# Rests of a three-way bf16 split made on TensorE, stack rows ordered feature first, and maximum blocks in twos in the chunk loop

**Trace summary.** How to read it: one execution, slowest core, us unless ns; L and a number is a source line. 1 busy time by engine, 2 the same in 40 slices (tenths; PEclk the granted TensorE clock), 3 DMA queues, 4 the chain that set the end, 5 groups by cost and what they waited for, 6 DMA issues and landing times.

```text
span 645.2 us, 8521 instructions
## 1 busy us (share of the span) xinstructions
PE 581.9 (90%) x2978; PEld 231.5 (36%) x2978; DVE 475.8 (74%) x948; ACT 383.9 (60%) x521; POOL 130.2 (20%) x119
## 2 busy tenths in 40 slices
PE   3886775699799999999999999999999999999996
PEld 2563431256443333333333333333333333322221
DVE  7896777979567878787877787887787788788100
ACT  1653323212257766667776667777767676766895
POOL 6564216277300000000000000000000000067630
PEclk9876775789899999999999999999999999999999
DMA  5199815991100000000273000015710000011240
GB/s 141 49 142 231 271 49 184 156 165 56 28 8 20 15 15 13 17 17 10 60 121 63 14 13 22 13 26 80 117 31 16 17 13 16 11 39 49 51 115 17
DMA packets 44154, 40.17 MB, mean 62 GB/s; under 512 B 6384, under 2 KB 36208, under 8 KB 44112
## 3 DMA queue, kind: packets, MB, share of 16 engines
q1 hardware_dynamic: 40432, 35.30, 26.1%
q0 software_dynamic: 2048, 4.23, 2.6%
q10 hardware_dynamic: 1632, 0.10, 0.2%
HBM read 23.35 MB, written 16.07 MB: 61 GB/s over the span
## 4 chain that ended last, share of the span: by engine, by line
PE 67%; DVE 13%; issue 6%; POOL 5%; ACT 4%; DMA 3%; SPq 1%; ACTq 0%; POOLq 0%
PE PS L971 17%; PE PS L816 17%; PE PS L958 14%; DVE MXP L624 7%; PE PS L928 6%; POOL slot_x L433 5%; PE PS L923 4%; DMA split_scr<-U 2%; PE PS L845 2%; ACT U L547 2%; PE PS L933 1%; PE PS L943 1%; ACT KS L509 1%; PE PS L891 1%; DVE U L677 1%
## 5 line engine op out<-in xcount | busy, mean ns | idle before, releaser
L624 DVE TENSOR_REDUCE MXP<-PS 128x1 f32<-128x512 f32 x512 | 330.0, 686 | 104.3 <-PE PS L816 102.8
L547 ACT ACTIVATE U<-PS 128x1024 f32<-128x1024 f32 x256 | 252.8, 1022 | 66.1 <-PE PS L958 66.0
L816 PE MATMUL PS<-KS,QS 96*128 96x512 bf16 x512 | 192.2, 396 | 31.1 <-DVE MXP L624 27.4
L958 PE MATMUL PS<-QS,KS 99*128 99x512 bf16 x512 | 151.0, 379 | 1.5 <-ACT U L547 0.9
L971 PE MATMUL PS<-U 128*32 128x512 f32 x1024 | 136.4, 605 | 0.4 <-ACT U L547 0.4
L816 PEld LDWEIGHTS PS<-KS,QS 96*128 96x128 bf16 x512 | 49.1, 98 | 180.1 <-DVE MXP L624 156.9
L442 POOL COPY U<-VALL 128x544 f32 (+1 forms) x8 | 5.3, 664 | 386.7 <-PE PS L971 386.6
L958 PEld LDWEIGHTS PS<-QS,KS 99*128 99x128 bf16 x512 | 47.5, 98 | 61.3 <-ACT U L547 20.5
L928 PE MATMUL PS<-WGU,U 128*128 x82 | 45.7, 640 | 0.0
L971 PEld LDWEIGHTS PS<-U 128*32 128x32 f32 x1024 | 20.1, 108 | 47.5 <-issue 41.6
L569 ACT ACTIVATE U<-PS 128x512 f32<-128x512 f32 x16 | 9.6, 597 | 45.0 <-PE PS L891 45.0
(11 more groups left out here) (114 smaller groups left out, 502.5 us busy)
## 6 DMA issues: line engine op xcount, KB each, us to landing
split_scr<-U SPq DMA_DIRECT2D x16, 384.0 KB, 3.8
QS<-split_scr SPq DMA_DIRECT2D x18, 256.0 KB, 5.5
KS<-split_scr SPq DMA_DIRECT2D x18, 256.0 KB, 6.8
slot_x<-QS SPq DMA_DIRECT2D x1, 2795.0 KB, 12.4
U<-slot_x SPq DMA_DIRECT2D x43, 65.0 KB, 1.8
slot_y<-U SPq DMA_DIRECT2D x41, 64.0 KB, 1.5
RES<-in_x_dram SPq DMA_DIRECT2D x8, 256.0 KB, 3.1
QS<-split_scr SPq DMA_DIRECT2D x12, 128.0 KB, 7.8
```

The lines of the kernel that those rows point to most:

```text
L547: nc.scalar.activation(PR[:, (v % 2) * 2 + hp], PS[:, 2 * hp:2 * hp + 2, :], ACT.Exp, scale=SCALE).then_inc(p_done, 1)
L624: nc.vector.tensor_reduce(MXP[:, slot, row, j % 2:j % 2 + 1], PS[:, 4 + j % 2, :], AX.X, ALU.max).then_inc(a_max, 1)
L816: mm(PS[:, 4 + kh, :], QS[0:KR, par, head, qt * P:(qt + 1) * P], KS[0:KR, par, head, kh * CH:(kh + 1) * CH], start=True, stop=True).then_i ...
L958: last = mm(PS[:, 2 * hp + j, :], KS[0:KM, b % 2, head, kt * P:(kt + 1) * P], QS[0:KM, b % 2, head, qh * CH:(qh + 1) * CH], start=True, st ...
```

**Starting point.**

- profiled execution: 646.89 us
- its span: 645.2 us
- PE busy (TensorE matmul): 581.9 us, 90%
- DVE busy (VectorE): 475.8 us, 74%
- ACT busy (ScalarE): 383.9 us, 60%
- POOL busy (GpSimd): 130.2 us, 20%
- from 200 to 600 us: PE busy, granted clock: 390.9 of 400 us, 1.00
- from 57 to 67 us: PE and DVE busy, granted clock: 8.94 and 7.99 of 10 us, 0.63
- from 67 to 77 us: PE and DVE busy, granted clock: 7.10 and 9.79 of 10 us, 0.71
- from 77 to 87 us: PE and DVE busy, granted clock: 6.71 and 7.40 of 10 us, 0.84
- last block before the routing ends: at 106.4 us
- first scatter, last scatter issued: at 123.8 and 163.1 us

**Computes.**

```
xn  = layernorm(x)                                   # eps 1e-5, no weights
q,k,v = lowrank(xn, U, V, b)                         # 8 heads of 16 features
attn = softmax(q k^T / 4) v                          # per batch and head, 1024 x 1024
xf  = layernorm(xn) * ln_w + ln_b
top = argmax(xf @ router_w); score = sigmoid(max)    # one of 8 experts
out = x + attn + xn + silu(w xf @ gate_e) * (w xf @ up_e) @ down_e   # w = score, e = top
        + silu(xf @ sh_gate) * (xf @ sh_up) @ sh_down
```

**Patch.** VectorE no longer subtracts part 0 from a float32 copy, and GpSimd no longer makes part 2. ScalarE reads each part straight from the PSUM bank of the projection. TensorE then adds minus identity times that part into the same bank, which leaves the rest there. Query and key projections of chunks 1 and 3 use banks 4 and 5, the others 2 and 3. Stack rows are ordered by feature and then slot. Two small VectorE operations on the variance go to GpSimd, normalization uses a tensor_scalar. The chunk loop has 32 maximum blocks, in twos at four places in each of the last four iterations, and the shared-expert loop 36. The shared gate and up matmuls of chunk 0 come ahead of the ranking, and the ones rows of KS are written by ScalarE in four pieces in the shared-expert loop.

```diff
-    CHUNK_BLOCKS = ((0, 0), (0, 0), (0, 0), (0, 0), (0, 0), (0, 6), (6, 6), (6, 6), (6, 6))
+    CHUNK_BLOCKS = ((0, 0, 0, 0),) * 5 + ((2, 2, 2, 2),) * 4
-    GAP_BLOCKS, ROUTE_BLOCKS = (1, 1, 1, 1), 12
-    PRE_AT, PRE_STAGES, PRE_NM = (24, 28), {"yx": 0, "gu": 1, "ht": 3}, {13: 0}
+    GAP_BLOCKS, ROUTE_BLOCKS = (1, 1, 1, 2), 12
+    PRE_AT, PRE_STAGES, PRE_NM = (24, 28), {"yx": 0, "gu": 1, "ht": 3}, {18: 0}
...
+        def qk_bank(c):
+            return 4 if c in (1, 3) else 2
...
-                return T[slot * DH:(slot + 1) * DH, b % 2, heads, :], src[:, heads, :]
+                return T[slot:KR:NSLOT, b % 2, heads, :], src[:, heads, :]
...

+                s = v % 2
                 pool.wait_ge(var_done, v + 1)
+                nc.gpsimd.tensor_scalar(RSTD[:, s, 0, :], MV[:, s, :, 1], 1.0, EPS, ALU.mult, ALU.add)
+                o.done(nc.gpsimd.tensor_scalar(RSTD[:, s, 1, :], MV[:, s, :, 1], 1.0 + EPS, EPS * EPS, ALU.mult, ALU.add))
...
-                    nc.gpsimd.tensor_tensor(PARTS[:, s, :, 2, :], QF[:, s], PARTS[:, s, :, 1, :],
-                                            ALU.subtract).then_inc(parts_done, 1)
...

+                def split(part):
+                    for k in range(2):
+                        act.wait_ge(*((rest_ps, 4 * (n - 1) + 2 * (part - 1) + k + 1) if part else (qk_ps, 2 * (n - 1) + k + 1)))
+                        ins = nc.scalar.activation(PARTS[:, z, k, part, :], PS[:, qk_bank(n - 1) + k, :], ACT.Identity,
+                                                   bias=BQK[:, k:k + 1])
...
-                    for k in range(2):
-                        nc.scalar.activation(QF[:, z, k, :], PS[:, 2 + k, :], ACT.Identity, bias=BQK[:, k:k + 1])
-                        last = nc.scalar.activation(PARTS[:, z, k, 0, :], PS[:, 2 + k, :], ACT.Identity, bias=BQK[:, k:k + 1])
-                    last.then_inc(qk_ev, 1)
+                    split(0)
...

+                    split(1)
...

-                    nc.scalar.activation(PARTS[:, z, :, 1, :], QF[:, z], ACT.Copy).then_inc(part1_done, 1)
+                    split(2)
...

-                nc.vector.scalar_tensor_tensor(RSTD[:, s, 0, :], MV[:, s, :, 1], 1.0, EPSV[:, 0, :], ALU.mult, ALU.add)
-                nc.vector.scalar_tensor_tensor(RSTD[:, s, 1, :], MV[:, s, :, 1], 1.0 + EPS, EPSV[:, 1, :],
-                                               ALU.mult, ALU.add).then_inc(var_done, 1)
...
-                    last = nc.vector.scalar_tensor_tensor(dst(j), RES[:, c * TC + j, :], MV[:, c % 2, j, 0:1],
-                                                          RSTD[:, c % 2, which, j:j + 1].to_broadcast([P, D]),
-                                                          ALU.subtract, ALU.mult)
+                    last = nc.vector.tensor_scalar(dst(j), RES[:, c * TC + j, :], MV[:, c % 2, j, 0:1],
+                                                   RSTD[:, c % 2, which, j:j + 1], ALU.subtract, ALU.mult)
...
-                    dve.wait_ge(qk_ev, q + 1)
-                    nc.vector.tensor_tensor(QF[:, q % 2], QF[:, q % 2], PARTS[:, q % 2, :, 0, :], ALU.subtract).then_inc(rest_done, 1)
...

+            def project(c):
+                bank, xT = qk_bank(c), XNT[:, c % 2, :]
...
+                if c >= 2:
+                    pe.wait_ge(parts_done, c - 1 if c <= 4 else c)
+                for k in range(2):
+                    mm(PS[:, bank + k, :], WQKV[:, k, :], xT, start=True, stop=True).then_inc(qk_ps, 1)
...
+            def subtract_part(c, part):
+                for k in range(2):
+                    pe.wait_ge(part_done, 4 * c + 2 * part + k + 1)
+                    mm(PS[:, qk_bank(c) + k, :], MIDB[:, :], PARTS[:, c % 2, k, part, :], start=False, stop=True,
+                       skip_group_check=True).then_inc(rest_ps, 1)
...
             for n in range(NCH + 1):
...
+                    project(n - 1)
+                blocks(n, 0)
+                if n:
+                    project_v(n - 1)
+                    subtract_part(n - 1, 0)
+                blocks(n, 1)
...

+                blocks(n, 2)
                 if n:
+                    subtract_part(n - 1, 1)
                     logits(n - 1)
-                for m in chunk_blocks(n, 1):
-                    block(None, m)
+                blocks(n, 3)
```

More of the change, by code:

```diff
@@ L60, in build_kernel @@
     NM_AT = {4 * (QUADS - LEAD) + 3: 1, 4 * (2 * QUADS - LEAD) + 5: 2}
-    CHUNK_BLOCKS = ((0, 0), (0, 0), (0, 0), (0, 0), (0, 0), (0, 6), (6, 6), (6, 6), (6, 6))
-    HEAD_BLOCKS = sum(sum(halves) for halves in CHUNK_BLOCKS)
-    GAP_BLOCKS, ROUTE_BLOCKS = (1, 1, 1, 1), 12
-    PRE_AT, PRE_STAGES, PRE_NM = (24, 28), {"yx": 0, "gu": 1, "ht": 3}, {13: 0}
+    CHUNK_BLOCKS = ((0, 0, 0, 0),) * 5 + ((2, 2, 2, 2),) * 4
+    HEAD_BLOCKS = sum(sum(parts) for parts in CHUNK_BLOCKS)
+    GAP_BLOCKS, ROUTE_BLOCKS = (1, 1, 1, 2), 12
+    PRE_AT, PRE_STAGES, PRE_NM = (24, 28), {"yx": 0, "gu": 1, "ht": 3}, {18: 0}
     NPRE, NTB = len(PRE_AT), len(TILE_AT)
@@ L115, in build_kernel @@
         XNT = U1[:, 1024:2048].rearrange("p (s n) -> p s n", s=2)
-        QF = U1[:, 2048:4096].rearrange("p (s k n) -> p s k n", s=2, k=2)
         PARTS = U1[:, 4096:7168].bitcast(BF16).rearrange("p (s k a n) -> p s k a n", s=2, k=2, a=NPART)
@@ L151, in build_kernel @@
         IDB = sb("IDB", [P, P], BF16)
+        MIDB = sb("MIDB", [P, P], BF16)
         TRI = sb("TRI", [P, P])
@@ L158, in build_kernel @@
         NHALF = sb("NHALF", [P, 2, TC])
-        EPSV = sb("EPSV", [P, 2, TC])
         LG = sb("LG", [P, NT, E])
@@ L193, in build_kernel @@
         xn_done, z_done, res_done = (sem(n) for n in ("xn_done", "z_done", "res_done"))
-        xnT_ps, xnT_ev, qk_ps, v_ps, qk_ev, v_ev = (sem(n) for n in ("xnT_ps", "xnT_ev", "qk_ps", "v_ps", "qk_ev", "v_ev"))
+        xnT_ps, xnT_ev, qk_ps, v_ps, v_ev = (sem(n) for n in ("xnT_ps", "xnT_ev", "qk_ps", "v_ps", "v_ev"))
         zT_ps, xfT_ev, lg_ps = (sem(n) for n in ("zT_ps", "xfT_ev", "lg_ps"))
-        rest_done, part1_done, parts_done = sem("rest_done"), sem("part1_done"), sem("parts_done")
+        part_done, rest_ps, parts_done = sem("part_done"), sem("rest_ps"), sem("parts_done")
         parts_out = [sem(f"parts_out{s}") for s in range(2)]
@@ L211, in build_kernel @@
         s_ps, p_done, pv_done, o_ev, o_done = (sem(n) for n in ("s_ps", "p_done", "pv_done", "o_ev", "o_done"))
-        ones_set, vst_done, out_stored = sem("ones_set"), sem("vst_done"), sem("out_stored")
+        ones_set, ones1_set, vst_done, out_stored = (sem(n) for n in ("ones_set", "ones1_set", "vst_done", "out_stored"))
         block = ctx.enter_context(nc.Block())
@@ L232, in pre_blocks, with chunk_blocks @@
             return range(first, min(first + GAP_BLOCKS[gap], 4 * (QUADS + LEAD)))
-        def chunk_blocks(n, half):
-            first = sum(sum(halves) for halves in CHUNK_BLOCKS[:n]) + sum(CHUNK_BLOCKS[n][:half])
-            return range(first, first + CHUNK_BLOCKS[n][half])
+        def chunk_blocks(n, part):
+            first = sum(sum(parts) for parts in CHUNK_BLOCKS[:n]) + sum(CHUNK_BLOCKS[n][:part])
+            return range(first, first + CHUNK_BLOCKS[n][part])
+        def qk_bank(c):
+            return 4 if c in (1, 3) else 2
         def route_blocks(half):
@@ L380, in _ @@
                                     base=0, pattern=[[1, P]], channel_multiplier=-1).then_inc(consts, 1)
+            o.done(nc.gpsimd.memset(MIDB[:, :], 0.0))
+            nc.gpsimd.affine_select(out=MIDB[:, :], in_=MIDB[:, :], compare_op=ALU.not_equal, fill=-1.0,
+                                    base=0, pattern=[[-1, P]], channel_multiplier=1).then_inc(consts, 1)
             mask = BLK[:, :].rearrange("p (j d) -> p j d", j=HG)
@@ L403, in _ @@
             block_diagonal_factors()
-            for n in range(NCH + 1):
+            for n in range(NCH):
                 if n + 1 < NCH:
@@ L411, in _ @@
                     nc.gpsimd.tensor_tensor(RES[:, t, :], RES[:, t, :], XN[:, n % 2], ALU.add).then_inc(res_done, 1)
-                if n >= 1:
-                    s = (n - 1) % 2
-                    pool.wait_ge(part1_done, n)
-                    nc.gpsimd.tensor_tensor(PARTS[:, s, :, 2, :], QF[:, s], PARTS[:, s, :, 1, :],
-                                            ALU.subtract).then_inc(parts_done, 1)
-            pool.wait_ge(parts_done, NCH)
+            pool.wait_ge(res_done, NCH)
             nc.gpsimd.iota(PREF[:, :, :], pattern=[[0, NT], [-1, E]], base=E, channel_multiplier=0,
@@ L424, in _ @@
                            allow_small_or_imprecise_dtypes=True).then_inc(consts, 1)
-            pool.wait_ge(consts, 3)
-            nc.gpsimd.memset(KS[KR:KM, 1, :, :], 1.0).then_inc(ones_set, 1)
-            pool.wait_ge(ones_set, 2)
+            pool.wait_ge(consts, 4)
+            nc.gpsimd.memset(KS[KR:KM, 1, :, :], 1.0).then_inc(ones1_set, 1)
+            pool.wait_ge(ones1_set, 1)
             pool.wait_ge(place_done, 1)
@@ L484, in _ @@
                 s, z = n % 2, (n - 1) % 2
```

(110 more changed lines are left out.)

**After the run.** New time over old: 0.985, so faster.

The changed kernel takes 637.32 us (median of 4 runs, 632.8 to 638.91) against 646.07 us of the kernel before in the same measurement: ratio 0.985, 95% interval 0.983 to 0.9871, so 9 us less. The profiled execution took 637.24 us, with a span of 635.5 us.

A forecast was written before the change was run, and what follows sets the result against it. The prediction took VectorE to set the chunk-loop iterations with maximum blocks. It summed 8 us from iterations plus 4 from the store wait less 4 given back to 8 us, from 646.5 to 638.5 us, range 630 to 645.5.

The forecast's parts named there:

- Iterations of the chunk loop from 14.3 to 11 us, 8 us won: Chunk loop: VectorE sets the iterations; relieved, the four with blocks take 11 us each, 13 us at most, 8 counted.
- The wait for the store shrinks by 4 us: Chunk loop: the 7.4 us wait for the store of the parts shrinks by about 4 us through feature-first rows.
- a load spread over more partitions: Stack loads: feature-first rows spread each load over more partitions, so the 7.4 us store wait shrinks by about 4 us.
- Identity matmuls at 0.47 us, 15 us in all: TensorE gets 32 identity matmuls of 512 columns at 0.47 us, so 15 us, less ten blocks, 4.7 us.
- Blocks moved behind the chunk loop cost 2 to 3 us: Shared-expert loop: of ten blocks, six nearly fit before the first routed tile; four behind it cost 2 to 3 us.
- the shared gate and up matmuls delay the ranking by 1 us: Ahead of the ranking: the shared gate and up matmuls may delay it by 1 us.
- Normalization a little shorter: Chunk loop: the change takes a little of the normalization off VectorE; no separate size given.
- 4 us given back: Behind the chunk loop: moved blocks cost 2 to 3 us and a ranking delay 1 us; the sum subtracts 4.
- The forecast slower side: Chunk loop: extra matmuls make TensorE the limit, iterations 14 to 15 us, moved blocks cost 7 us; about 650 us; slower 0.08.

**Why the prediction was right in its time and wrong in its terms.**

The main cause of the measured 9 us is the order of the stack rows. Undone alone it put the kernel at 643.0 us against 637.3 us, which is 5.7 us; done alone on the kernel before it gave 3.7 us. The stack loads of 128 KB landed after 3.4 us and not 8.3 us (medians with the new and the old order), so the store of the third chunk's parts, which stands behind twelve of them, took 3.8 us and not the 11.0 us of the kernel before, and ScalarE's split of the fifth chunk, which waits for that store, began sooner. The rest is the earlier end of the split (without the new row order and block places the change gave 2.5 us), while the places of the blocks moved the time by 0.9 us, which is not resolved.

- **Iterations of the chunk loop from 14.3 to 11 us, 8 us won: wrong in mechanism and size.** The prediction took VectorE as what sets an iteration with its maximum blocks and counted its relief. VectorE did lose 20.8 us of work, but in the loop this turned into waiting for TensorE's score blocks (14.1 us before, 29.9 us after, from 15 to 160 us). The iterations lasted 14.0 and 12.8 us, before 14.9 and 14.3 us. From the fifth chunk's split to the router logits it was 54.1 us before and 50.9 us after, 3.2 us won. With the blocks at their old places and all else changed it was 53.7 us, so 2.8 of the 3.2 us go with the ten blocks fewer, and little is left for the work taken off VectorE. Of that work the first variance operation (8.5 us) lay ahead of the iterations with twelve blocks: 8.3 us of it ran before 48 us. In place of a busy VectorE the changed loop shows TensorE busy 44.3 of 56 us from 40 to 96 us at a granted clock of 0.77, and the two engines waiting for each other: VectorE 21.0 us for score blocks, TensorE's transposes 7.2 us for VectorE's normalization. No run shows which of these sets an iteration. With the rests made by VectorE again the stretch was even shorter, 46.8 us, though VectorE had 41.6 us of work from 44 to 96 us and not 35.6 us; but that is one execution, 3.8 us faster than the median of its kernel.
- **The wait for the store shrinks by 4 us: right about the wait, undersized in what it moves.** The wait went from 7.4 to 2.8 us, but the split behind it began 8.4 us sooner: 4.7 us from the shorter wait and 3.7 us because ScalarE came to it sooner. The prediction left the second out. The split through PSUM has no VectorE or GpSimd in its chain, so the second chunk's parts, and with them the loads, came 3.4 us sooner; with the rests made by VectorE and GpSimd again they came 2.6 us later than in the changed kernel. The loads' own issue took back 2.3 us. The reason that the prediction gave, a load spread over more partitions, is not what the change does: a load fills 16 partitions in either order, and they only lie six apart now.
- **Identity matmuls at 0.47 us, 15 us in all: sized nearly right (0.43 us each), but their price in the kernel's time stays open.** With these matmuls cut to 16 columns the kernel took 638.5 us and gained nothing: the projections beside them slowed from 839 to 949 ns at a lower granted clock, so TensorE's busy time from 40 to 96 us fell by 0.9 us only.
- **Blocks moved behind the chunk loop cost 2 to 3 us, the shared gate and up matmuls delay the ranking by 1 us: the first held.** The lead over the kernel before shrank from 11.8 us at the first scatter to 9.5 us at the first scores, so by 2.2 us. From the router logits to the first scatter it was 16.7 us before and 16.5 us after, no delay. No run took these matmuls alone.
- **Normalization a little shorter: no gain.** One operation took 0.343 us before and 0.342 us after.

So the prediction's sum of 8 us for the iterations, 4 us for the store and 4 us given back came out near 3 + 8 - 2: one term was 5 us too large, another 4 us too small, and the sum of 638.5 us met 637.3 us by their cancelling. That the total met is luck in part. The forecast slower side, iterations of 14 to 15 us and blocks paid in full, missed the loads: iterations of 14.0 us did come, and the kernel was still 9 us faster.

The Trainium skill, SBUF — State Buffer, Door 1: The DMA port swizzle, says that a transfer's rate depends on how many of SBUF's 16 ports its partitions reach. By its map 16 neighbouring partitions reach 4 ports, and a slot's 16 partitions in steps of six reach 13 or 14, an estimate from that map. The traces agree in direction: with the old and the new order 128 KB landed after 8.3 and 3.4 us, 256 KB after 16.0 and 9.1 us.

**What to carry to other kernels.**

Before pricing the compute that a change moves, look at what the first idle gap of the stage waits for; here one store queued behind twelve slow loads held the loop, and the target partitions of the loads were the cheapest lever. Work taken off an engine shortens a loop only until the next in-order engine holds it, so ask what stands behind each new wait in the program of the engine that receives the work. Check a prediction by its milestones too: this one had the right end with two wrong terms.

**What the hardware showed that was not expected.**

- With the identity matmuls cut from 512 to 16 columns their neighbours ran slower, by one execution of each kernel: granted clock 0.76 to 0.74 from 44 to 96 us, projections 839 to 949 ns. The Trainium skill, TensorE: Matmul & The Clock Gate, What's actually happening, says that activity is what releases the lower clock; this trace agrees.
- The same kernel varied with the granted clock of its whole span: the changed one took 632.8 us at 0.972, 637.2 us at 0.964 and 638.9 us at 0.958; with the row order undone 638.9 us at 0.969 and 644.2 us at 0.956. This limits what differences of 2 us say.
- A small VectorE operation of 128 x 4 elements was held by a long one of GpSimd. The kernel before, timeline from 29 to 33 us:

```profile
29.67 2.12 POOL L415 TENSOR_TENSOR U<-U 128x1024 bf16<-128x1024 f32 x1 [2.25 <-ACT U L506]
...
29.74 2.07 DVE L601 SCALAR_TENSOR_TENSOR RSTD<-MV,EPSV 128x4 f32<-128x4 f32 x1
...
31.73 0.15 DVE L602 SCALAR_TENSOR_TENSOR RSTD<-MV,EPSV 128x4 f32<-128x4 f32 x1
```

  It ended with GpSimd's operation; the like one behind it took 0.15 us. Four of the group's five took 2.07 or 2.08 us beside such an operation of GpSimd, and one without it took 0.16 us, so its 8.5 us were mostly that. The Trainium skill, SBUF — State Buffer, Who interferes with whom, says that a VectorE instruction with two SBUF inputs contends with a GpSimd instruction that reads SBUF; this trace agrees.
- Loads to partitions in steps of six took SyncE 0.59 us to issue, those to neighbouring partitions 0.43 us, though they landed sooner.
